# Causal attention on eight cores: the short row tile in reverse block order, its later key blocks in masked partitions of the long tile

### What is the reference?

```python
q = (h @ wq + bq).reshape(b, s, H, HD).transpose(0, 2, 1, 3)   # k, v alike
q = q * cos + _rotate_half(q) * sin                            # k alike
scores = jnp.einsum('bhqd,bhkd->bhqk', q, k) / math.sqrt(HD)
scores = jnp.where(causal[None, None], scores, jnp.finfo(jnp.float32).min)
probs = jax.nn.softmax(scores.astype(jnp.float32), axis=-1).astype(q.dtype)
out = jnp.einsum('bhqk,bhkd->bhqd', probs, v)
out = out.transpose(0, 2, 1, 3).reshape(b, s, H * HD)
return out @ wo + bo
```

### What does the change do?

The rows of a core are now ordered by blocks 4, 5, 6, 7, 3, 2, 1, 0: the long tile comes first, and the short tile holds its blocks in reverse. So the short tile's key block b (b = 1 to 3) has probabilities only in its first 128 - 32 b partitions, and the long tile's key block 8 - b is masked in just those. `norm_short` writes the scaled block b of the short tile into these partitions of the long tile's block 8 - b, and one transpose turns both. A head has nine transposes in groups of 4, 1 and 4 in place of twelve in groups of 4, 4 and 4. The products of U for key blocks 5, 6 and 7 read 192, 128 and 64 columns of the two heads together instead of 256. The mask has 1536 columns instead of 1024. `ORDER` and its tables are the same. The diff, without the renamed slices of the convolution's own rows:

```diff
+EARLY = KB // 2
+BLOCKS = (4, 5, 6, 7, 3, 2, 1, 0)
+LONG, SHORT = 0, 1
...
-        self.mask = sb("mask", [P, SEQ])
+        self.mask = sb("mask", [P, SEQ + HALF])
...
-    both = [[sb(f"both_{part}{i}", [P, KB // 2, 2, ROWS], F32R) for part in "hl"] for i in range(2)]
-    late = [[sb(f"late_{part}{i}", [P, KB // 2, 2, P], F32R) for part in "hl"] for i in range(2)]
+    slots = [[sb(f"slots_{part}{i}", [P, EARLY, 2, ROWS], F32R) for part in "hl"] for i in range(2)]
+    middle = [[sb(f"middle_{part}{i}", [P, 2, P], F32R) for part in "hl"] for i in range(2)]
...
     def turned_probs(part, p, j, c):
         if c == 0:
-            return late[p % 2][part][:, :, j, :]
+            return slots[p % 2][part][:, :, j, 0:P]
         if c == 1:
-            return both[p % 2][part][:, 0:2, j, :]
-        return both[p % 2][part][:, 2:4, j, seen:ROWS]
+            return middle[p % 2][part][:, j, :]
+        return slots[p % 2][part][:, :, j, P:ROWS]
...
+    def to_turn(j, c):
+        long, short = ([prob[j][which][:, b * P:(b + 1) * P] for b in range(n)] for which, n in ((LONG, KB), (SHORT, EARLY)))
+        return (long[0:EARLY], [long[EARLY]], [short[0]] + [long[KB - b] for b in range(1, EARLY)])[c]
+
+    def weighed(part, p, b):
+        if b < EARLY:
+            return slots[p % 2][part][:, b, :, 0:ROWS - b * OWN], slice(0, ROWS - b * OWN)
+        if b == EARLY:
+            return middle[p % 2][part][:], slice(0, P)
+        first = (b - EARLY) * OWN
+        return slots[p % 2][part][:, KB - b, :, P + first:ROWS], slice(first, P)
...
+            elif op == "norm_short":
+                pool.wait_ge(long_normed, 2 * p + k + 1)
+                for b in range(EARLY):
+                    n, cols = P - b * OWN, slice(b * P, (b + 1) * P)
+                    to = prob[k][LONG][0:n, (KB - b) * P:(KB - b + 1) * P] if b else prob[k][SHORT][:, cols]
+                    ins = nc.gpsimd.tensor_scalar(to, prob[k][SHORT][0:n, cols], rinv[0:n, 2 * k + 1:2 * k + 2], 1.0,
+                                                  ALU.mult, ALU.mult)
+                ins.then_inc(short_normed, 1)
...
                 pe.wait_ge(long_normed, 2 * p + j + 1)
-                if c:
+                if c == 2:
                     pe.wait_ge(short_normed, 2 * p + j + 1)
...
-                blocks = range(KB // 2, KB) if c == 0 else range(2 * c - 2, 2 * c)
-                parts = [(0, b) for b in blocks] if c == 0 else [(short, b) for b in blocks for short in (1, 0)]
-                for at, (short, b) in enumerate(parts):
-                    ins = nc.tensor.transpose(ps_t[:, at * P:(at + 1) * P], prob[j][short][:, b * P:(b + 1) * P],
-                                              sh.ident[:])
+                for at, block in enumerate(to_turn(j, c)):
+                    ins = nc.tensor.transpose(ps_t[:, at * P:(at + 1) * P], block, sh.ident[:])
...
                 for b in range(KB):
-                    first = b * OWN if b < KB // 2 else P
                     for n, (x, y) in enumerate(WHOLE):
-                        probs = both[p % 2][y][:, b, :, first:ROWS] if b < KB // 2 else late[p % 2][y][:, b - KB // 2]
-                        ins = nc.tensor.matmul(out[:, :, first:ROWS], sh.tok[x][:, b, k * P:(k + 1) * P], probs,
+                        probs, cols = weighed(y, p, b)
+                        ins = nc.tensor.matmul(out[:, :, cols], sh.tok[x][:, b, k * P:(k + 1) * P], probs,
                                                start=(b + n == 0), stop=(b == KB - 1 and n == 2))
```

More of the change, by code:

```diff
@@ L241, in __init__, with tile_of @@
         self.ident_loaded, self.tables_loaded, self.expert_loaded = sem("ident_loaded"), sem("tables_loaded"), sem("expert_loaded")
+def tile_of(g):
+    return (SHORT, LONG)[g]
 def conv_layer(nc, sh, t, ctx, room):
@@ L365, in step @@
                 pool.wait_ge(const_loaded, 16 * len(constants))
-                nc.gpsimd.tensor_tensor(sh.base[:, g, :], sh.base[:, g, :], bo_rows[:], ALU.add).then_inc(based, 1)
+                nc.gpsimd.tensor_tensor(sh.base[:, tile_of(g), :], sh.base[:, tile_of(g), :], bo_rows[:], ALU.add).then_inc(based, 1)
         return step
@@ L418, in step @@
                 act.wait_ge(picked, g + 1)
-                nc.scalar.activation(sh.x2_own[:, g, :], ps_t[:, 0, 0:D], ACT.Copy).then_inc(own_x2, 1)
+                nc.scalar.activation(sh.x2_own[:, tile_of(g), :], ps_t[:, 0, 0:D], ACT.Copy).then_inc(own_x2, 1)
             elif op == "own_f":
@@ L422, in step @@
                 for c in range(DC):
-                    ins = nc.scalar.activation(own_f[:, c, g * P:(g + 1) * P], ps_t[:, 0, c * P:(c + 1) * P],
+                    ins = nc.scalar.activation(own_f[:, c, tile_of(g) * P:(tile_of(g) + 1) * P], ps_t[:, 0, c * P:(c + 1) * P],
                                                ACT.Identity, bias=lnp[:, 1, c:c + 1], scale=lnp[:, 0, c:c + 1])
@@ L497, in step @@
                 dve.wait_ge(own_x2, g + 1)
-                nc.vector.bn_stats(own_stats[:, g, :], sh.x2_own[:, g, :]).then_inc(own_stat, 1)
+                nc.vector.bn_stats(own_stats[:, g, :], sh.x2_own[:, tile_of(g), :]).then_inc(own_stat, 1)
             elif op == "own_aggr":
@@ L509, in step @@
                 for dst, w, done in ((own_z, 1, own_normed), (sh.base, 0, own_h0)):
-                    nc.vector.tensor_scalar(dst[:, g, :], sh.x2_own[:, g, :], own_mv[:, g, 0:1], own_rstd[:, g, w:w + 1],
+                    nc.vector.tensor_scalar(dst[:, tile_of(g), :], sh.x2_own[:, tile_of(g), :], own_mv[:, g, 0:1], own_rstd[:, g, w:w + 1],
                                             ALU.subtract, ALU.mult).then_inc(done, 1)
             elif op == "own_h":
-                rows = slice(g * P, (g + 1) * P)
+                rows = slice(tile_of(g) * P, (tile_of(g) + 1) * P)
                 dve.wait_ge(own_f_done, g + 1)
@@ L569, in step @@
                 for r in range(TG):
-                    ins = nc.tensor.matmul(ps_t[r * OWN:(r + 1) * OWN, 0, 0:D], pick[:], xs[g][:, r, :], start=True, stop=True)
+                    at = OWN * BLOCKS[tile_of(g) * TG:].index(g * TG + r)
+                    ins = nc.tensor.matmul(ps_t[at:at + OWN, 0, 0:D], pick[:], xs[g][:, r, :], start=True, stop=True)
                 ins.then_inc(picked, 1)
@@ L575, in step @@
                 for c in range(DC):
-                    ins = nc.tensor.transpose(ps_t[:, 0, c * P:(c + 1) * P], own_z[:, g, c * P:(c + 1) * P], sh.ident[:])
+                    ins = nc.tensor.transpose(ps_t[:, 0, c * P:(c + 1) * P], own_z[:, tile_of(g), c * P:(c + 1) * P], sh.ident[:])
                 ins.then_inc(own_turned, 1)
@@ L700, in turned @@
         return query[j][part][:] if r == 2 else keys[j][part][:, r * HALF:(r + 1) * HALF]
-    seen = 2 * OWN
     def turned_probs(part, p, j, c):
         if c == 0:
-            return late[p % 2][part][:, :, j, :]
+            return slots[p % 2][part][:, :, j, 0:P]
         if c == 1:
-            return both[p % 2][part][:, 0:2, j, :]
-        return both[p % 2][part][:, 2:4, j, seen:ROWS]
+            return middle[p % 2][part][:, j, :]
+        return slots[p % 2][part][:, :, j, P:ROWS]
     def turned_psum(c):
[L714 to L717, removed]
+        if c == 1:
+            return ps_t[:, 0:P]
+        return ps_t[:].rearrange("p (b q) -> p b q", q=P)
+    def to_turn(j, c):
[8 more added lines that the diff above has]
+        return slots[p % 2][part][:, KB - b, :, P + first:ROWS], slice(first, P)
     def sync(sp):
@@ L737, in step @@
                 nc.gpsimd.tensor_tensor(swp[:, k % 2, 0:n], swp[:, k % 2, 0:n], table(1, r), ALU.mult).then_inc(sin_done, 1)
-            elif op in ("norm_long", "norm_short"):
-                short, done = ((0, long_normed), (1, short_normed))[op == "norm_short"]
+            elif op == "norm_long":
                 pool.wait_ge(recip_done, 2 * p + k + 1)
-                nc.gpsimd.tensor_scalar(prob[k][short][:], prob[k][short][:], rinv[:, 2 * k + short:2 * k + short + 1], 1.0,
-                                        ALU.mult, ALU.mult).then_inc(done, 1)
+                nc.gpsimd.tensor_scalar(prob[k][LONG][:], prob[k][LONG][:], rinv[:, 2 * k:2 * k + 1], 1.0,
+                                        ALU.mult, ALU.mult).then_inc(long_normed, 1)
+            elif op == "norm_short":
[6 more added lines that the diff above has]
+                ins.then_inc(short_normed, 1)
             elif op == "qk_hi":
@@ L831, in step @@
                 dve.wait_ge(s_done, 4 * p + k + 1)
-                ps, mask = ((ps_long[:], sh.mask[:]), (ps_short[:], sh.mask[:, HALF:SEQ]))[k % 2]
+                ps, mask = ((ps_long[:], sh.mask[:, 0:SEQ]), (ps_short[:], sh.mask[:, SEQ:SEQ + HALF]))[k % 2]
                 nc.vector.tensor_tensor_reduce(ps, ps, mask, scale=-SCALE, scalar=HUGE, op0=ALU.add, op1=ALU.min,
@@ L884, in step @@
                 ps = (ps_long, ps_short)[short]
-                q = slice(0, P) if short else slice(P, ROWS)
```

(9 more changed lines are left out.)

### Where does the old version spend its time?

One profiled execution on the slowest core, in us unless ns is written; L12 is line 12 of the kernel. 1 busy time (PEld: TensorE's weight loads), 2 busy tenths in 40 slices (PEclk: granted clock), 3 DMA queues, 4 the chain that ended last, 5 costly groups with the idle time before them and its releaser, 6 DMA issues.

```text
span 328.9 us, 4860 instructions; the slowest of 8 cores (323.3 to 328.9 us)
## 1 busy us (share of the span) xinstructions
PE 283.1 (86%) x1622; PEld 244.9 (74%) x1622; DVE 229.5 (70%) x468; ACT 196.5 (60%) x363; POOL 191.3 (58%) x199
## 2 busy tenths in 40 slices
PE   6398797484887689989999999999999989788796
PEld 5276595474565478878988988988988978687695
DVE  4467378554877977887887887887887885323675
ACT  1346656403569857868878768768768765311150
POOL 1016817506669687846768768668668658640620
PEclk9669799676779979999999999999999999999789
DMA  6970000000203001030100300300300301021000
GB/s 158 307 238 0 3 0 1 2 0 0 65 0 127 3 9 54 15 116 2 64 2 4 124 3 7 122 0 13 116 2 19 111 2 45 18 66 64 0 2 32
DMA packets 7071, 15.78 MB, mean 48 GB/s; under 512 B 1796, under 2 KB 3848, under 8 KB 6920
## 3 DMA queue, kind: packets, MB, share of 16 engines
q1 hardware_dynamic: 7048, 15.48, 15.2%
HBM read 15.22 MB, written 0.26 MB: 47 GB/s over the span
## 4 chain that ended last, share of the span: by engine, by line
PE 64%; DVE 13%; ACT 8%; issue 8%; POOL 3%; DMA 3%; SPq 0%; DVEq 0%; ACTq 0%; POOLq 0%
PE b_ps_ring L917 18%; PE b_ps_ring L869 13%; PE b_ps_long L889 7%; PE a_ps_in L597 6%; PE b_ps_t L902 5%; ACT b_swp L771 4%; PE b_ps_ring L928 3%; DMA a_wi<-w_in_t_dram 3%; PE b_ps_short L889 3%; PE c_ps_h L1172 2%; DVE b_ps_ring L816 2%; DVE a_ps_in L486 2%; PE a_ps_out L610 2%; PE b_ps_w L936 1%; DVE a_zn L461 1%
## 5 line engine op out<-in xcount | busy, mean ns | idle before, releaser
L771 ACT ACTIVATE b_swp<-b_ps_ring,bias 64x512 f32<-64x512 f32 (+1 forms) x96 | 58.7, 612 | 17.9 <-PE b_ps_ring L869 16.2
L737 POOL TENSOR_TENSOR b_swp<-b_swp,rope 128x512 f32<-128x512 f32 x32 | 41.4, 1296 | 41.1 <-ACT b_swp L771 40.5
L816 DVE SCALAR_TENSOR_TENSOR b_ps_ring<-b_ps_ring,bias,rope 128x512 f32<-128x512 f32 x32 | 24.1, 754 | 8.8 <-ACT b_swp L771 8.7
L823 DVE TENSOR_TENSOR b_ps_ring<-b_ps_ring,b_swp 128x512 f32<-128x512 f32 (+1 forms) x48 | 29.0, 604 | 1.3 <-POOL b_swp L737 0.6
L486 DVE SCALAR_TENSOR_TENSOR a_ps_in<-a_xi,a_par,a_ps_in 128x512 f32<-128x512 f32 x24 | 17.6, 750 | 13.4 <-ACT a_ps_in L397 12.6
L792 ACT ACTIVATE b_both_h<-b_ps_t 128x512 fp32r<-128x512 f32 (+1 forms) x32 | 17.4, 542 | 16.1 <-PE b_ps_t L902 16.0
L206 POOL TENSOR_TENSOR vo_l<-raw_vo,vo_h 128x512 fp32r<-128x512 f32 x20 | 25.8, 1291 | 0.9
L902 PE MATMUL b_ps_t<-ident,b_prob_long 128*128 128x128 f32 x128 | 25.7, 275 | 0.7 <-DVE b_both_l L841 0.6
L197 POOL TENSOR_TENSOR qk_l<-raw_qk,qk_h 128x512 fp32r<-128x512 f32 x20 | 25.8, 1293 | 0.6
L833 DVE CUSTOM_DVE_ANT_0 b_ps_long<-b_ps_long,mask 128x1024 f32<-128x1024 f32 x16 | 19.7, 1232 | 8.5 <-PE b_ps_long L889 8.5
L869 PE MATMUL b_ps_ring<-h_h,qk_h 128*128 128x512 f32 x64 | 23.1, 443 | 2.6 <-POOL qk_l L197 1.3
(11 more groups left out here) (222 smaller groups left out, 878.1 us busy)
## 6 DMA issues: line engine op xcount, KB each, us to landing
raw_qk<-w_qk_dram SPq DMA_DIRECT2D x10, 512.0 KB, 3.4
raw_vo<-w_vo_dram SPq DMA_DIRECT2D x10, 512.0 KB, 3.3
a_wi<-w_in_t_dram SPq DMA_DIRECT2D x1, 1024.0 KB, 8.8
rope<-rope_dram SPq DMA_DIRECT2D x1, 1024.0 KB, 11.2
a_x<-x_dram SPq DMA_DIRECT2D x2, 256.0 KB, 2.8
a_x<-x_dram SPq DMA_DIRECT2D x1, 512.0 KB, 6.9
a_wo<-w_out_t_dram SPq DMA_DIRECT2D x1, 512.0 KB, 9.2
mask<-mask_dram SPq DMA_DIRECT2D x1, 512.0 KB, 10.6
```

Of the source, the lines that this page charges most:

```text
L737: nc.gpsimd.tensor_tensor(swp[:, k % 2, 0:n], swp[:, k % 2, 0:n], table(1, r), ALU.mult).then_inc(sin_done, 1)
L771: ins = nc.scalar.activation(swp[to, k % 2, 0:n], ring("proj", k, p)[of, 0:n], ACT.Identity, bias=sh.bias[of, int(r < 2), head:head + 1])
L816: nc.vector.scalar_tensor_tensor(out=ps, in0=ps, scalar=sh.bias[:, int(r < 2), head:head + 1], in1=table(0, r), op0=ALU.add, op1=ALU.mult) ...
L823: nc.vector.tensor_tensor(ps, ps, swp[:, k % 2, 0:n], ALU.add).then_inc(added, 1)
```

### What were the times without the change?

| | |
|---|---|
| median of 3 runs | 330.81 us (330.1 to 331.54) |
| span of the profiled execution, slowest core | 328.9 us |
| spans of the eight cores | 323.3 to 328.9 us |
| TensorE busy | 283.1 us (86%) |
| VectorE busy | 229.5 us (70%) |
| ScalarE busy | 196.5 us (60%) |
| GpSimd busy | 191.3 us (58%) |
| chain that ended last, share of TensorE | 64% |

### What was predicted before the run?

The prediction took TensorE to bound the kernel in the attention. 5.2 us for transposes plus 1.3 for narrower products, less 1.5 for bubbles, gave about 5 us saved, so 325.8 us, range 322.5 to 340.

### Faster or slower?

Change in run time: -1.1%.

The changed kernel takes 327.1 us (median of 4 runs, 326.71 to 327.74) against 330.81 before: a ratio of 0.9887, 95% interval 0.9869 to 0.9904, so 3.7 us less (3.2 to 4.3). The profiled execution spans 324.9 us. Some executions of the later runs had one die at a lower clock; their times are left out, and periods are taken from cores that kept their clock.

The account below looks back on a forecast made before the run.

Parts of the forecast that it names:

- 5.2 us for the transposes: TensorE in attention: six fewer transposes a pair, starts 0.11 us apart, save 0.65 us a pair, 5.2 in eight pairs.
- 1.3 for the narrower products: Value products of the last three key blocks: floor about 0.11 us against 0.12, 18 a pair save 0.01 us each.
- 1.5 given back to bubbles: GpSimd's scaling in four pieces adds 1.6 us a pair; RoPE queues behind it, so about 1.5 us is lost in all.
- TensorE bounds the attention, and a product is worth its pace: Attention: TensorE busy 26.7 of 27 us; a removed product saves the distance between two starts, not its 270 ns.
- The rival, that narrow products lose the fast form: Value products under 256 columns cost 391 ns against 280, 2.0 us a pair; kernel about 341 us; chance of slower 0.28.
- ScalarE's and VectorE's copies of the turned blocks shrink and have slack: Copies of the turned rows in attention: they shrink by 256 columns a head, and both engines have slack.

Follow-up runs that it names:

- the three kernels with a shorter cosine: The changed kernel with one projected piece's cosine over 256 columns: alone 327.6 us; with the third copy at 384 columns 327.3 us; with the sine shortened too 325.6 us.

### Why was the prediction nearly right, and where its sum was wrong?

The prediction was 325.8 us, 5.0 us less, by three terms: 5.2 us for the transposes, 1.3 for the narrower products, and 1.5 given back to bubbles (idle gaps of TensorE) behind GpSimd. Measured were 327.1 us, 3.7 less. The main cause of the gain is the one that it named: six fewer transposes a pair on the engine that bounds the attention. The transposes with their copies alone, the value products left at 256 columns, shortened the stretch from pair 1 to pair 7 by 2.7 of the 3.3 us that the whole change gives there (139.67 us before, 136.97 so, 136.37 with the whole change).

- TensorE bounds the attention, and a product is worth its pace: right. The two places with three fewer transposes each became 0.33 to 0.34 us shorter, 0.66 to 0.67 us a pair; forecast were 0.65. By eight pairs that is about 5.3 us.
- The 18 narrower products of a pair save 0.01 us each, as a start comes no sooner than 0.11 us after another: a floor is there (0.08 to 0.11 us between starts), but the term was too large. With this part alone the period of a pair fell from 24.46 to 24.36 us, 0.10 where 0.16 were forecast. A run of nine saves 0.12 to 0.14 us, and the step behind it loses 0.07 to 0.09 of it. The rival, that narrow products lose the fast form and cost 2 us a pair, is refuted by the same run. Its price was no pace either: it was read from durations (391 ns for a plain f32 product, 280 for a split one), and the forecast itself had said that a product is worth the distance between starts.
- ScalarE's and VectorE's copies of the turned blocks shrink and have slack, so they cost nothing: this step failed. In sum they shrink, but the third copy of a head grew from 384 to 512 columns, 0.24 us more through both engines, and there TensorE was close behind: it needs the PSUM bank that this copy empties for the next head's transposes. Copied with 384 columns again from the third pair on, the period fell from 23.94 to 23.83 us, and the stretch from pair 1 to pair 7 from 136.37 to 135.46. Busy shares could not show this; the chain of one bank's transpose, copy, copy and next transpose could.
- GpSimd's longer scaling costs 1.5 us in bubbles: this step failed too. A loss of about that size is there, but GpSimd's scaling does not cause it. With the scaling in one instruction again, 1.4 us less of GpSimd's work in 27 us, the period stayed at 23.94. Besides the copy the loss is a wait for a ring slot, one of three PSUM buffers that projections, value products and V share in turn. Where a group of transposes stood between the scores and the second run of value products, TensorE now comes to the next projection about 0.33 us sooner, while the slot is freed by a chain of fixed length (RoPE's swap, cosine and sine and their sum, then the low part of the keys). It waits 0.14 us: its load starts 0.25 us after the load before, and 0.11 once the slot is free in time. With cosine and sine of one projected piece shortened, the period fell from 23.94 to 23.80; with the cosine alone it did not, as the sum then waited for the sine.

Put together, an estimate from these rows: eight pairs of 0.67 us for transposes and 0.10 for products, less 0.11 for the copy and 0.14 for the slot, make 4.2 us; measured are 3.2 to 4.3. The two losses are each measured alone, and that they add up is part of the estimate: no run removed both. They make 2.0 us in eight pairs. The sum came near by luck: the 1.5 us put to the wrong engine had about the size of the two losses that were there.

What stays open: in the profiled execution three of the eight cores lost 1.55 us more between pair 0 and pair 1, and a fourth 1.50 us in its last pair, at a fall of their clock (below). The slowest core, which sets the time, was none of them. First pairs as long stood on 6, 2 and 2 of eight cores in the profiles of the three kernels with a shorter cosine, and on none with the narrow products alone, the wide products or the smaller copy. How often it happens, and whether the change makes it likelier, was not settled.

### What carries over to other kernels?

When work is taken from an engine that is busy all the time, lay the period side by side, step for step, and look at every wait whose other side keeps its length: when TensorE reaches a step 0.33 us sooner and the other side was ready only 0.2 us ahead of it, it now waits the rest. Look at each copy by itself and not at their sum; a regrouping that shrinks the sum can lengthen the one that is waited for. And a probe that shortens one of two chains which end together shows nothing until both are shortened.

### What did the runs show of the hardware?

The narrow F32R products have a floor. With own weights of 128 columns, 192, 128 and 64 columns start 0.08 to 0.11 us apart, nine of them in 0.92 us, where 256 columns took 0.12 each and 512 took 0.23. In the runs of narrow products the weight loads themselves start 0.11 us apart, as here in the changed kernel (core 2):

```profile
183.06 0.19 PEld L944 LDWEIGHTS b_ps_ring<-b_slots_h,tok_h 128*128 128x128 f32 x1
183.18 0.19 PEld L944 LDWEIGHTS b_ps_ring<-b_slots_l,tok_h 128*128 128x128 f32 x1
183.29 0.19 PEld L944 LDWEIGHTS b_ps_ring<-b_slots_h,tok_l 128*128 128x128 f32 x1
```

The Trainium skill, "TensorE: Matmul & The Clock Gate", section "LDWEIGHTS (loading the stationary operand)", puts a load at its columns divided by 1.2 GHz, an estimate of 107 ns for 128. The distance between the starts of loads agrees with it, 0.11 us. The same page of the Trainium skill, section "Back-to-back issue gap", has 81 ns for each product of 128 columns in a sustained stream. Here the split products of 128 columns start 0.08 to 0.11 us apart, 0.10 on the mean, and the measurement decides.

A run of such products is followed by a loss of 0.07 to 0.09 us in the next step, though the trace shows no wait: with the narrow products alone, the first two products of the projection took 0.32 us, the next two 0.23. The same projection lost 0.07 with wide products too, where TensorE had waited for the ring slot before it. That the loads have lost their lead over the products would explain both; this was only argued.

A load on TensorE that waits for VectorE started 0.11 us after the end of VectorE's instruction in the profile, at the ring slot (183.43 to 183.54) as at the copy (210.80 to 210.91).

In the profiled execution of the changed kernel three cores fell from a clock of 1.00 to the level of 1.2 GHz for about 3 us, between the first value product of pair 0 and that of pair 1. Windows of core 4 (length, then busy time and count of PE, PEld, DVE, ACT, POOL, then PEclk, DMA share, GB/s):

```profile
137.00:139.00 2.00, 1.05 (x7) 0.89 (x7) 1.34 (x4) 1.94 (x5) 1.80 (x4) 1.00 0.45 174
139.00:141.00 2.00, 1.76 (x5) 1.45 (x6) 1.48 (x4) 1.21 (x3) 1.72 (x3) 0.69 0.00 0
141.00:143.00 2.00, 2.00 (x6) 1.51 (x6) 1.22 (x3) 0.00 (x0) 0.68 (x1) 0.50 0.17 27
143.00:145.00 2.00, 2.00 (x18) 2.00 (x17) 1.34 (x5) 1.90 (x4) 0.00 (x0) 0.95 0.62 236
```

TensorE was busy about half of the two microseconds ahead of the fall, and core 0, with 1.05 us in the same stretch of its own pair, kept its clock. The fall made this stretch 27.1 us long on three cores, against 25.57 on the undisturbed ones. Core 5 fell in the same way in its last pair, whose stretch took 18.91 us instead of 17.41. Neither stood on any of the eight cores in the profile before.
